# Where a row's attention sums are read out of PSUM: by VectorE directly, or copied to SBUF by ScalarE tile by tile

### What does this kernel compute?

```python
Wh = x @ W.T
sim = Wh @ Wh.T / (norms * norms.T + EPS)
mask = (adj > 0) | eye(N)
alpha = softmax(where(mask, sim, -inf), axis=1)
x = layernorm(x + alpha @ Wh)                       # attention layer
mask = (adj > 0);  deg = mask.sum(1)
agg = mask @ x / maximum(deg, 1)
out = relu(concat([x @ W_self + b_self, agg @ W_nb + b_nb]) @ W_comb + b_comb)
x = layernorm(x + out)                              # aggregation layer
```

### What was edited?

The last `attend` of a row, and the first, go tile by tile (both blocks of tile 0, then of tile 1, ...) and not block by block. In the last one each of the first three tiles signals its end (`tile_summed`), the fourth by `attended`. ScalarE waits for each tile and copies it, with its weight sum, from PSUM to a new SBUF buffer `sums`, behind its part of the new row's third unit (`k == LEAD - 1`); that copy now signals `attn_read`, which TensorE waits for. VectorE reads `sums` where it read PSUM, and does so behind the new row's fourth unit instead of the second; the moments follow behind the first unit of the next iteration and the normalisation behind its second (before: behind the third and the fourth unit of the first iteration). The eighth row is still read from PSUM by VectorE.

```diff
+        sums = sb("sums", [P, SUB, D + 1], f32)
...
-                for kk in range(2):
-                    jb = NC * (2 * pair_of(k) + kk) + c
-                    row = values[:, ds(jb, 1), :].rearrange("p o w -> p (o w)")
-                    for t in range(SUB):
-                        if first and kk == 0 and s > 0:
-
-                            pe.wait_ge(attn_read, SUB * (s - 1) + t + 1)
...
+                rows = [values[:, NC * (2 * pair_of(k) + kk) + c, :] for kk in range(2)]
+                in_turn = [(kk, t) for kk in range(2) for t in range(SUB)]
+                by_row = [(kk, t) for t in range(SUB) for kk in range(2)]
+                for kk, t in by_row if first or end else in_turn:
+                    row = rows[kk]
+                    if first and kk == 0 and s > 0:
+
+                        pe.wait_ge(attn_read, SUB * (s - 1) + t + 1)
...
+                    if end and kk == 1 and t < SUB - 1:
+                        last.then_inc(tile_summed, 1)
                 last.then_inc(attended, 1)
...
+            def copy_sums(s):
+
+                since(act, mixed_done, SUB * s)
+                for t in range(SUB):
+                    if t < SUB - 1:
+                        act.wait_ge(tile_summed, (SUB - 1) * s + t + 1)
+                    else:
+                        act.wait_ge(attended, UPS * (s + 1))
+                    nc.scalar.copy(sums[:, t, :], out_ps[:, t, 0:D + 1]).then_inc(attn_read, 1)
+
             def iteration(s, c):
                 for k in range(UNITS):
                     unit_exps(s, c, k)
+                    if s > 0 and c == 0 and k == LEAD - 1:
+                        copy_sums(s - 1)
...
             def read_attention(s):
 
-                dve.wait_ge(attended, UPS * (s + 1))
+                if s < NS - 1:
+                    dve.wait_ge(attn_read, SUB * (s + 1))
+                else:
+                    dve.wait_ge(attended, UPS * NS)
+                source = sums if s < NS - 1 else out_ps
                 dve.wait_ge(x_in, 16 * NC)
-                since(dve, attn_read, SUB * s)
+                since(dve, mixed_done, SUB * s)
                 since(dve, ln_done, s)
-                nc.vector.reciprocal(rsum[:], out_ps[:, :, D]).then_inc(rs_done, 1)
+                nc.vector.reciprocal(rsum[:], source[:, :, D]).then_inc(rs_done, 1)
...
                 for t in range(SUB):
-                    row = X[:, ds(SUB * s + t, 1), :].rearrange("p o d -> p (o d)")
-                    nc.vector.scalar_tensor_tensor(mixed[:, t, :], out_ps[:, t, 0:D], rsum[:, t:t + 1], row,
-                                                   ALU.mult, ALU.add).then_inc(attn_read, 1)
+                    nc.vector.scalar_tensor_tensor(mixed[:, t, :], source[:, t, 0:D], rsum[:, t:t + 1],
+                                                   X[:, SUB * s + t, :], ALU.mult, ALU.add).then_inc(mixed_done, 1)
...
-                    if finish and s > 0 and k == LEAD - 2:
+                    if s > 0 and (c, k) == (0, UNITS - 1):
                         read_attention(s - 1)
-                    if finish and s > 0 and k == UNITS - 2:
-                        dve.wait_ge(attn_read, SUB * s)
+                    if s > 0 and (c, k) == (1, 0):
+                        dve.wait_ge(mixed_done, SUB * s)
                         moments_of(mixed_tile, s - 1)
-                    if finish and s > 0 and k == UNITS - 1:
+                    if s > 0 and (c, k) == (1, 1):
                         normalise(x_tile(s - 1), mixed_tile, s - 1)
...
             read_attention(NS - 1)
-            dve.wait_ge(attn_read, SUB * NS)
+            dve.wait_ge(mixed_done, SUB * NS)
```

More of the change, by code:

```diff
@@ L171, in gnn_kernel @@
         unpacked, diag_done = sem("unpacked"), sem("diag_done")
-        sims, exps, highs, lows, masked, attended = (
-            sem("sims"), sem("exps"), sem("highs"), sem("lows"), sem("masked"), sem("attended"))
+        sims, exps, highs, lows, masked, attended, tile_summed, mixed_done = (
+            sem("sims"), sem("exps"), sem("highs"), sem("lows"), sem("masked"), sem("attended"),
+            sem("tile_summed"), sem("mixed_done"))
         rs_done, rs_scaled, attn_read = sem("rsum_done"), sem("rsum_scaled"), sem("attn_read")
@@ L515, in attend @@
                     pe.wait_ge(vl_done, values_split(k))
-                for kk in range(2):
-                    jb = NC * (2 * pair_of(k) + kk) + c
-                    row = values[:, ds(jb, 1), :].rearrange("p o w -> p (o w)")
-                    for t in range(SUB):
-                        if first and kk == 0 and s > 0:
-                            pe.wait_ge(attn_read, SUB * (s - 1) + t + 1)
[L523 to L530, removed]
+                rows = [values[:, NC * (2 * pair_of(k) + kk) + c, :] for kk in range(2)]
[5 more added lines that the diff above has]
+                        pe.wait_ge(attn_read, SUB * (s - 1) + t + 1)
+                    hi = Ph[:, k, kk, t * P:(t + 1) * P]
+                    lo = Pl[:, k, kk, t * P:(t + 1) * P]
+                    nc.tensor.matmul(out_ps[:, t, 0:D + 1], hi, row[:, 0:D + 1],
+                                     start=first and kk == 0, stop=False, skip_group_check=True)
+                    nc.tensor.matmul(out_ps[:, t, 0:D], hi, row[:, LOW:LOW + D],
+                                     start=False, stop=False, skip_group_check=True)
+                    last = nc.tensor.matmul(out_ps[:, t, 0:D + 1], lo, row[:, 0:D + 1],
+                                            start=False, stop=end and kk == 1, skip_group_check=True)
+                    if end and kk == 1 and t < SUB - 1:
+                        last.then_inc(tile_summed, 1)
                 last.then_inc(attended, 1)
```

### What does the profiler show before the change?

How to read it: one execution, slowest core, us unless ns; L and a number is a source line. 1 busy time by engine, 2 the same in 40 slices (tenths; PEclk the granted TensorE clock), 3 DMA queues, 4 the chain that set the end, 5 groups by cost and what they waited for, 6 DMA issues and landing times.

```text
span 903.9 us, 16040 instructions
## 1 busy us (share of the span) xinstructions
PE 860.1 (95%) x5830; PEld 575.6 (64%) x5830; DVE 615.9 (68%) x1638; ACT 356.9 (39%) x408; POOL 29.2 (3%) x43
## 2 busy tenths in 40 slices
PE   6887999999999999989999999899999999999995
PEld 5663666666667767767777778786555555555553
DVE  2776967786697687787797887897454454454554
ACT  3997767555655546445454442022101100100100
POOL 1110000000000000000000000000000000000000
PEclk9998999999999999999999999999999999999998
DMA  7751899876688798889999999980000000000000
GB/s 268 252 206 52 260 337 306 234 222 201 191 216 229 194 230 243 233 228 228 257 257 262 252 247 193 173 160 1 1 24 0 24 23 0 23 23 0 23 23 23
DMA packets 210569, 142.75 MB, mean 158 GB/s; under 512 B 131280, under 2 KB 202320, under 8 KB 202320
## 3 DMA queue, kind: packets, MB, share of 16 engines
q1 hardware_dynamic: 208448, 140.54, 59.6%
q10 hardware_dynamic: 2064, 1.44, 0.5%
HBM read 76.94 MB, written 33.55 MB: 122 GB/s over the span
## 4 chain that ended last, share of the span: by engine, by line
issue 88%; DVE 3%; PE 3%; ACT 3%; DMA 1%; POOL 1%; SPq 0%; POOLq 0%; DVEq 0%; ACTq 0%
PE ps L436 1%; DMA exps_split<-in_x_dram 1%; DVE values L918 1%; ACT edges L691 1%; ACT square_junk L673 1%; ACT similar L681 1%; PE ps L483 1%; DVE exps_split L949 1%; PE ps L502 0%; DMA Ph<-in_L_gnn_W_dram 0%; PE ps L425 0%; DVE mask L838 0%; DVE Ph L973 0%; SPq L285 0%; DVE Pl L973 0%
## 5 line engine op out<-in xcount | busy, mean ns | idle before, releaser
L525 PE MATMUL ps<-values,Ph 128*128 128x257 f16 x1024 | 280.7, 274 | 10.5 <-DVE mixed L990 10.5
L527 PE MATMUL ps<-values,Ph 128*128 128x256 f16 x1024 | 281.5, 275 | 0.0
L529 PE MATMUL ps<-values,Pl 128*128 128x257 f16 x1024 | 279.7, 273 | 0.0
L570 PE MATMUL ps<-mask,values 128*128 128x512 f16 x1024 | 224.9, 379 | 0.4 <-DVE mask L867 0.4
L502 PE MATMUL ps<-similar 128*128 128x512 f16 x864 | 202.4, 383 | 5.5 <-DVE exps_split L949 3.5
L570 PEld LDWEIGHTS ps<-mask,values 128*128 128x128 f16 (+1 forms) x1024 | 99.7, 98 | 116.4 <-DVE mask L867 0.9
L867 DVE TENSOR_SCALAR mask<-words 128x512 uint16<-128x512 uint16 (+1 forms) x512 | 126.7, 288 | 52.6 <-PE ps L570 51.8
L728 ACT ACTIVATE ps<-ps,exp_bias 128x1024 f32<-128x1024 f32 (+1 forms) x80 | 80.1, 1001 | 203.6 <-PE ps L502 203.6
L949 DVE TENSOR_TENSOR exps_split<-ps,exps_split 128x1024 f16<-128x1024 f32 (+1 forms) x80 | 89.2, 1115 | 89.7 <-ACT exps_split L737 89.3
L502 PEld LDWEIGHTS ps<-similar 128*128 128x128 f16 x864 | 84.7, 98 | 94.2 <-DVE exps_split L949 4.7
L691 ACT ACTIVATE edges<-adj_in,minus_half 128x2048 uint8<-128x2048 int32 x64 | 128.5, 2009 | 24.0 <-DMA adj_in<-in_adj_dram 24.0
(11 more groups left out here) (109 smaller groups left out, 527.9 us busy)
## 6 DMA issues: line engine op xcount, KB each, us to landing
adj_in<-in_adj_dram SPq DMA_DIRECT2D x64, 1024.0 KB, 5.9
kept_exps<-exps_split SPq DMA_DIRECT2D x112, 256.0 KB, 3.0
X<-in_x_dram SPq DMA_DIRECT2D x4, 1024.0 KB, 9.2
out_dram<-similar SPq DMA_DIRECT2D x8, 512.0 KB, 2.9
exps_split<-in_x_dram SPq DMA_DIRECT2D x4, 512.0 KB, 4.5
mirror_in<-in_x_dram SPq DMA_DIRECT2D x4, 512.0 KB, 6.6
mirror_in<-kept_exps SPq DMA_TRANSPOSE x112, 4.3
mixed<-in_L_gnn_W_comb_dram ACTq DMA_DIRECT2D x1, 512.0 KB, 13.3
```

Source lines behind the costliest of these rows:

```text
L525: nc.tensor.matmul(out_ps[:, t, 0:D + 1], hi, row[:, 0:D + 1], start=first and kk == 0, stop=False, skip_group_check=True)
L527: nc.tensor.matmul(out_ps[:, t, 0:D], hi, row[:, LOW:LOW + D], start=False, stop=False, skip_group_check=True)
L529: last = nc.tensor.matmul(out_ps[:, t, 0:D + 1], lo, row[:, 0:D + 1], start=False, stop=end and kk == 1, skip_group_check=True)
L570: last = nc.tensor.matmul(ps[:, k, :], x1s[:, ds(jb, 1), at:at + P].rearrange("p o n -> p (o n)"), mask16[:, b, :], start=first and b == 0 ...
```

### How fast was the old version?

| | |
|---|---|
| median of 3 runs | 904.53 us (903.93 to 904.90) |
| the profiled execution: its time, its span | 905.65 us, 903.9 us |
| mean granted TensorE clock in it | 0.987 |
| PE (TensorE matmul) busy | 860.1 us, 95% |
| DVE (VectorE) busy | 615.9 us, 68% |
| ACT (ScalarE) busy | 356.9 us, 39% |
| DMA, mean over the span | 158 GB/s |

### What happened to the run time?

The edit saved 0.82% of the run time.

The changed kernel took 898.7 us (median of 5 runs, 893.89 to 899.30) against 904.9 us (5 runs, 903.93 to 906.52). The ratio is 0.9918, with a 95% interval of 0.989 to 0.9946: 7.4 us off, between 4.9 and 10.0. The change gains, by two thirds of the forecast 11.3 us. The median lies 1.2 us above the stated range; by the ratio, on the 904.53 us that the forecast started from, it would be 897.1 us, just inside it. The profiled execution took 899.3 us, the slowest of the five (they spread over 5.4 us, those of the kernel before over 2.6), its span was 897.5 us, its mean granted clock 0.990.

What follows compares the result with a forecast made beforehand. The prediction took TensorE to bound the stretch where the change acts. Stops worth 12.1 us, less 0.8 us for late copies, gave 11.3 us off 904.53 us: 893.2 us, range 890.0 to 897.5.

Steps and rivals of the forecast that it cites:

- Each stop is worth its idle time plus 0.27 us, 12.1 us in all: TensorE's six waits at row starts for VectorE's reading of the sums: 10.5 us idle plus 6 x 0.27, 12.1 us gained.
- ScalarE's copies come some tenths late in two boundaries, 0.8 us: At two row boundaries ScalarE first does the third unit's exponentials and conversion, so its copies come late: 0.8 us taken off.
- The strongest counter-case: ScalarE copies late at most boundaries, behind sign passes awaiting adjacency transfers; six stops of about 2 us remain, 905 us.
- VectorE's reading moves to where it has slack: VectorE's 2.4 us of reading the sums moves one to two units later, where it has slack and is no longer blocked.

### Why the direction was right and a third of the size missing

**The main cause of the outcome.** TensorE sets the pace, and it lost time at six row starts, waiting for VectorE to read the old sums out of PSUM. The copies by ScalarE took these stops away, 12.0 us, and with them 2.7 us of half clock that followed the two longest. From this 7.9 us came back as new waits, 6.5 us of it in the last two rows: the kernel ran into its own DMA traffic. There VectorE waits for blocks of exponentials that a transposing DMA brings back from DRAM, while 1 MB adjacency loads go through the same queue and the same DMA engines. With the transposed loads made plain, and nothing of VectorE's work changed, the changed kernel took 891.35 us (the kernel before 905.1 us on that chip) and waited for no mask. With only the adjacency loads of the last eight tiles made small it took 891.39 us (there the kernel before took 907.35 us) and waited for no mask either. With neither edit the changed kernel took 898.7 us, against 904.9. The stage of rows 2 to 8 adds up: 12.0 + 2.7 - 1.4 - 6.5 = 6.8 us. The 2.7 us that the forecast did not count made up for a part of the 6.5 us that it did not count either, so that the time came nearer to it than its steps were: that part is luck.

**"Each stop is worth its idle time plus 0.27 us, 12.1 us in all": right.** The stops cost 12.0 us. At the starts of rows 5 to 8 the changed kernel begins the new row 0.11 us behind the old one's last matmul, which is its pace. Adding to the listed idle time what the pipelined matmuls hide was right: with one matmul every 0.11 us, a gap shows less idle time than it costs.

**The half clock was not in the sum.** Behind stops of 2.46 and 2.91 us the granted clock fell to half, which cost 1.4 and 1.3 us in the next unit. The profile before showed it: 0.98 from 550 to 625 us, where the longest stop lies, 1.00 from 173 to 250 us, where there is none. The prediction read these windows for busy time only. The Trainium skill (TensorE: Matmul & The Clock Gate, Part 1) describes a gate that passes the array's clock in full or by half, 2.4 or 1.2 GHz, by how busy TensorE has been of late; the traces agree: 0.83 over 10 us around those stops, and 1.00 around stops of 1.15 us.

**"ScalarE's copies come some tenths late in two boundaries, 0.8 us": half the size, and the reason wrong.** Exponentials ahead of the copies cost 0.1 us at the start of row 3 (the new row starts 0.23 us behind the old one and not 0.11). At the start of row 4 the copies came late and cost 1.4 us, because ScalarE's conversion ahead of them waited for the store of older exponentials:

```profile
322.03 0.65 ACT L733 ACTIVATE ps<-ps,exp_bias 128x512 f32<-128x512 f32 x1
324.77 0.59 ACT L742 CAST exps_split<-ps 128x512 f16<-128x512 f32 x1 [2.09 <-DMA kept_exps<-exps_split]
325.25 1.21 ACT L753 COPY sums<-ps 128x257 f32<-128x257 f32 x4
```

The kernel before shows the same wait at the same place, 2.00 us, where nothing hung on it:

```profile
325.80 0.59 ACT L737 CAST exps_split<-ps 128x512 f16<-128x512 f32 x1 [2.00 <-DMA kept_exps<-exps_split]
```

With plain loads of the transposed exponentials this wait is gone from the changed kernel. The strongest counter-case, ScalarE held by a transfer, was thus real, but at one row start of seven and not at most.

**"VectorE's reading moves to where it has slack": this step failed.** VectorE was 68% busy on average, and its mean slack was taken for slack at each place. In row 7 it stood idle 3.98 us for a late block, and had then to mask, read, normalise and mask again against TensorE's pace. The transfers were as slow in the kernel before, where DMA was already at a share of 1.13:

```profile
475.00:550.00 75.00, 73.31 (x590) 56.82 (x589) 58.75 (x164) 32.48 (x34) 1.01 (x1) 1.00 1.13 249
```

The block in question landed 8.1 us behind its issue there and 7.7 us in the changed kernel. But TensorE's own stops had given it time: it landed 5.0 us behind the row's first value matmul, and 7.1 us in the changed kernel. Without transposed loads the change gained 11.6 us in rows 2 to 8 and not 6.8. It was not the new place of the reading: with VectorE's reading put back into its old places the kernel took 902.19 us, kept waits for masks of 3.9 us and gained new ones of 3.8 us for low parts in early rows (on that chip the kernel before took 905.1 us). Nor was it, in row 7, VectorE's load: with the mixing, moments and normalisation of seven rows cut to 8 of 256 columns it still took 897.15 us, and row 7 kept a wait of 2.5 us. Only row 8, which has no adjacency loads and where VectorE is all but full (busy in 45.1 of the 50 us from 565 us), needed both: there the smaller load alone removed the waits.

**The parts of the change.** Only the hand-over and the later reading matter. With the last and first unit of a row in block order again the kernel took 897.58 us, 0.9905 of the kernel before on its chip, where the changed kernel took 0.9918: the same within their intervals.

**Issued late, or long on the way?** Both, by the traces. The adjacency loads and the transposed loads are issued from one queue, in order, and in row 7 of the changed kernel that queue is issuing for 49.4 of 54.8 us, with plain loads for 20.1 of 51.4 us. The block for which VectorE idled 3.98 us was issued 0.6 us ahead of the row's first value matmul and landed 7.7 us later. With plain loads it took 7.5 us too, but was issued 8.6 us ahead. With small adjacency loads it was issued 4.8 us ahead and took 3.5 us.

**What stays open.** Why a transposed load holds the queue longer beside the adjacency loads (one that took 1.2 us to issue elsewhere took 4.4 us there) is not shown, nor whether a second queue would have kept the gain: no run changed the order of issue alone.

### What carries over to other kernels?

When a stop of the limiting engine is removed, look at which transfers and which second engine were catching up during that stop: where the DMA share is near or above 1, or the queue that issues the transfers is seldom free, part of the gain may come back as waits. Read the row of each stage, not the mean share of an engine, and see whether its idle time ends on a DMA. Count a stop with what the clock did behind it, since the removed stops of 2.46 and 2.91 us gave back 1.3 to 1.4 us more than their own length.

### What did the runs show of the hardware?

The fall to half clock followed single stops inside a stage that is otherwise without a gap: behind 2.0 us (the next unit 6.90 us and not 5.24), 2.46, 2.53 and 2.91 us, and not behind those of 1.15 and 1.70 us in the same stage, nor behind one of 1.88 us with little finishing work on VectorE, nor one of 1.91 us with VectorE's reading in its old places. Transposed loads from DRAM took the DMA engines' share from 0.77 to 1.11 at about the same GB/s (239 and 228). They also took the queue longer to issue: four of them 8.09 us and four plain loads of the same bytes 2.37 us. A transposed load issued right behind a 1 MB load landed 7.7 us later, and 3.5 us later behind one of 64 KB.
